# Output stage moved into the next tile's period, and the gate's row and column sums made on TensorE

### What is the reference?

```python
def _L0_conv_ref(x, ...):   # attention over the 16x16 pooled image, upsampled, projected, batch-normalised
    ...
def _L1_conv_ref(x, w1, b1, gn_gamma, gn_beta, w_dw, b_dw, w_pw, b_pw, w_fp, b_fp):
    ...
    gx = x.reshape(bg, cg, h, w)                       # 512 groups of 32 channels, 64 x 64 pixels
    x_h = gx.mean(axis=3, keepdims=True)
    x_w = gx.mean(axis=2, keepdims=True)
    cat = jnp.concatenate([x_h, jnp.transpose(x_w, (0, 1, 3, 2))], axis=2)
    hw = jnp.einsum('oc,bcln->boln', w1, cat) + b1[None, :, None, None]
    xh_g, xw_g = (hw[:, :, :h], hw[:, :, h:])
    gated = gx * jax.nn.sigmoid(xh_g) * jax.nn.sigmoid(jnp.transpose(xw_g, (0, 1, 3, 2)))
    x1 = (gated - mu) / jnp.sqrt(var + EPS) * gn_gamma[...] + gn_beta[...]   # mu, var over the pixels
    dw = lax.conv_general_dilated(gx, w_dw, ...)       # depthwise 3x3
    x2 = jnp.einsum('oc,bchw->bohw', w_pw, dw + b_dw) + b_pw[None, :, None, None]
    fm = jnp.abs(jnp.fft.rfft2(gx, norm='ortho')).mean(axis=-1)
    freq_feat = _bilinear_resize(fm, h, w)[:, None] * w_fp.sum(axis=1)[...] + b_fp[...]
    s1 = jax.nn.softmax(x1.mean(axis=(-2, -1)), axis=-1)
    s2 = jax.nn.softmax(x2.mean(axis=(-2, -1)), axis=-1)
    wts = jnp.einsum('bc,bchw->bhw', s1, x2) + jnp.einsum('bc,bchw->bhw', s2, x1)
    return (gx * jax.nn.sigmoid(wts[:, None] + freq_feat)).reshape(b, c, h, w)
...
x = x + _L0_conv_ref(_gn(x), ...)
x = x + _L1_conv_ref(_gn(x), ...)                      # x is (16, 1024, 64, 64) float32; _gn has 32 groups
```

### Which lines change?

The arguments, the tanh and the products of tile i-1 are now made in period i, between the row transforms. The mean is added by VectorE. The row reduction on VectorE (L981) and the column sums on GpSimd (L495, L501) are gone: the totals come from the additions (`accum_out`), the column sums from eight 512-wide products of the gate's weights with the tile (`column_gate`), the row sums from the row transform's result (`row_sums`). The gate by columns stays in the forming of the tile, the gate by rows is applied in the next period. The square sums are made by quarters, and several PSUM banks are given to other steps.

```diff
+    rsel = np.zeros((2, HH, 2, NG, 2, HH, 2))
+    for j in range(2):
+        for e in range(2):
+            for h in range(HH):
+                rsel[j, h, e, 2 * j + e, :, h, :] = np.array([[1, 1], [1, -1]]) / 16
+    c["row_sel"] = rsel.reshape(P, NG * 2 * 64)
...
+                    front_root(i + 1, 1 - u)
+
+            front_root(0, 0)
+            with pool.Fori(0, NT // 2 - 1) as pr:
...
+            def gate_columns(i, u):
+
+                act.wait_ge(vector_gate.sem, vector_gate.at(i, "cols"))
+                act.activation(SHW[u][:, 64:128], CS, ACT.Tanh, bias=half[:, 0:1],
+                               scale=0.5 / 64).then_inc(scalar_gate.done("sigc"), 1)
+
+            def gate_rows(i, u):
 
                 act.wait_ge(tensor_gate.sem, tensor_gate.at(i, "w1"))
-                act.activation(SHW[u], bank[7][:, 128:256], ACT.Tanh, bias=half[:, 0:1],
-                               scale=0.5).then_inc(scalar_gate.done("sig"), 1)
+                act.activation(SHW[u][:, 0:64], bank[7][:, 128:192], ACT.Tanh, bias=half[:, 0:1],
+                               scale=0.5).then_inc(scalar_gate.done("sigr"), 1)
...
@@ -620,6 +627,10 @@
                                    ACT.Copy).then_inc(scalar_turn.done(f"a{k}"), 1)
                     if k == 2 and before is not None:
                         frequencies(before)
+                    if k == 3:
+                        if before is not None:
+                            frequency_map(before)
+                        gate_columns(i, u)
                 edge = bank[2][:, TURN + P:2 * TURN].rearrange("p (t g) -> p t g", g=NG)
                 act.activation(TP[0:64, :, 33, :], edge[64:128, :], ACT.Copy).then_inc(scalar_turn.done("pad0"), 1)
...
@@ -668,43 +674,63 @@
...
+            def frequency_map(i):
+
+                act.wait_ge(tensor_back.sem, tensor_back.at(i, "fmap"))
+                if begun(i - 1):
+                    act.wait_ge(map_stored, 16 * (2 * i))
+                act.activation(MAP[:, 1], bank[6][:, 384:512], ACT.Copy).then_inc(scalar_spectrum.done("fmap"), 1)
...
+            def sigmoid(i, q):
+
+                act.wait_ge(tensor_back.sem, tensor_back.at(i, f"arg{q}"))
                 r = ARG_ROWS[q]
-                act.activation(SIG[r], SIG[r], ACT.Identity, bias=MEAN[u],
-                               scale=0.5).then_inc(scalar_back.done(f"mean{q}"), 1)
+                if begun(i - 1):
+                    act.wait_ge(stored[r], 16 * (i))
+                rows = SIG[r].rearrange("p (h w) -> p h w", w=W)
+                act.activation(rows if r < 2 else rows[:, ::-1, :], pair[0][:, :].rearrange("p (h w) -> p h w", w=W),
...
             def period(i, u, new=True):
+                back = begun(i - 1)
+                rows_done(i, 0)
+                gate_softmax(i)
+                rows_done(i, 1)
+                if back:
+                    sigmoid(i - 1, 0)
+                rows_done(i, 2)
+                if back:
+                    sigmoid(i - 1, 1)
+                rows_done(i, 3)
+                if back:
+                    sigmoid(i - 1, 2)
+                    sigmoid(i - 1, 3)
+                gate_rows(i, u)
+                nyquist(i)
+                squares(i, 0)
+                squares(i, 1)
                 gate_stats(i)
-                gate_softmax(i)
-                for k in range(4):
-                    rows_done(i, k)
+                squares(i, 2)
                 if new:
-                    front(i + 1, 1 - u)
-                spectrum(i, u, new)
+                    front(i + 1, 1 - u, 0)
+                squares(i, 3)
+                if new:
+                    for q in range(1, 4):
+                        front(i + 1, 1 - u, q)
+                root(i, 0)
+                root(i, 1)
                 group_sums(i)
                 if new:
-                    turned(i + 1, i)
+                    turned(i + 1, 1 - u, i)
                 else:
                     frequencies(i)
-                back(i)
-
...
 
-            def add_low(i, u, qs=range(4)):
-                if 0 in qs:
+            def add_low(i, u, q):
+                if q == 0:
                     dve.wait_ge(x_landed, 16 * (i + 1))
-                    if begun(i - 2):
-                        dve.wait_ge(vector_back.sem, vector_back.at(i - 2, "mul3"))
-                for q in qs:
-
-                    dve.wait_ge(tensor_front.sem, tensor_front.at(i, f"up{q}"))
-                    s = slice(q * 1024, q * 1024 + 1024)
-                    dve.tensor_tensor(natural_rows(X[u], q), XS[:, s].rearrange("p (h w) -> p h w", w=64),
...
-                dve.wait_ge(vector_front.sem, vector_front.at(i, "r64"))
-                dve.tensor_scalar(X[u], X[u], par[:, 6:7], par[:, 7:8], ALU.mult, ALU.add).then_inc(vector_front.done("gx"), 1)
-
...
+            def column_sums(i):
+                dve.wait_ge(tensor_gate.sem, tensor_gate.at(i, "cols"))
+                dve.tensor_reduce(CS, bank[4][:, :].rearrange("p (a w) -> p w a", w=W), axis=AX.X,
+                                  op=ALU.add).then_inc(vector_gate.done("cols"), 1)
...
+                dve.tensor_scalar(SHW[u][:, 64:128], SHW[u][:, 64:128], 0.5, 0.5, ALU.mult, ALU.add).then_inc(vector_gate.done("gatec"), 1)
+                dve.wait_ge(vector_gate.sem, vector_gate.at(i, "gatec"))
                 if begun(i - 1):
                     dve.wait_ge(tensor_back.sem, tensor_back.at(i - 1, "gsum"))
                 grid = X[u].rearrange("p (h w) -> p h w", h=64)
                 dve.tensor_tensor(ggrid, grid, SHW[u][:, 64:128].unsqueeze(1).to_broadcast([P, 64, 64]),
                                   op=ALU.mult).then_inc(vector_gate.done("t1"), 1)
 
+            def largest(i):
+                dve.wait_ge(tensor_gate.sem, tensor_gate.at(i, "lrow"))
+                dve.tensor_reduce(SM[:, 10:11], bank[7][:, 320:352], axis=AX.X, op=ALU.max,
+                                  negate=True).then_inc(vector_gate.done("max"), 1)
+
+            def row_sums(i):
+                dve.wait_ge(tensor_gate.sem, tensor_gate.at(i, "rows"))
+                dve.tensor_copy(RS, bank[7][:, 416:480]).then_inc(vector_gate.done("rows"), 1)
+
             def gate_rows(i, u):
-                dve.wait_ge(vector_gate.sem, vector_gate.at(i, "t1"))
+                dve.wait_ge(scalar_gate.sem, scalar_gate.at(i, "sigr"))
+                dve.tensor_scalar(SHW[u][:, 0:64], SHW[u][:, 0:64], 0.5, 0.5, ALU.mult, ALU.add).then_inc(vector_gate.done("gater"), 1)
...
+            def add_mean(i, u, q):
+                dve.wait_ge(vector_back.sem, vector_back.at(i, f"mul{q}"))
+                r = ARG_ROWS[q]
+                dve.tensor_scalar(SIG[r], SIG[r], 0.5, PAR[u][:, 2:3], ALU.mult,
+                                  ALU.add).then_inc(vector_back.done(f"mean{q}"), 1)
+
+            def outputs(i, u, between=None):
+                multiply(i, u, 0)
+                multiply(i, u, 1)
+                add_mean(i, u, 0)
+                multiply(i, u, 2)
+                add_mean(i, u, 1)
+                if between is not None:
+                    row_sums(between)
+                multiply(i, u, 3)
+                add_mean(i, u, 2)
+                add_mean(i, u, 3)
 
             def period(i, u, new=True):
 
-                if new:
-                    add_low(i + 1, 1 - u, range(2))
-                weights(i)
-                if new:
-                    add_low(i + 1, 1 - u, range(2, 4))
-                    sums(i + 1, 1 - u)
-                constant(i)
-                weight_map(i)
+                largest(i)
+                if begun(i - 1):
+                    outputs(i - 1, 1 - u, i)
+                else:
...
+                    row_sums(i)
+                gate_rows(i, u)
+                gate_small(i)
                 nyquist(i)
                 squares(i, 0)
                 squares(i, 1)
                 if new:
+                    add_low(i + 1, 1 - u, 0)
+                squares(i, 2)
+                if new:
+                    add_low(i + 1, 1 - u, 1)
+                squares(i, 3)
+                if new:
+                    add_low(i + 1, 1 - u, 2)
+                    add_low(i + 1, 1 - u, 3)
+                weights(i)
+                constant(i)
+                weight_map(i)
+                if new:
                     variance(i + 1, 1 - u)
                     normalise(i + 1, 1 - u)
-                    gate_input(i + 1, 1 - u)
-                squares(i, 2)
-                squares(i, 3)
-                if new:
-                    filter_mean(i + 1, 1 - u)
                 frequency_sum(i, 0)
                 frequency_sum(i, 1)
                 if new:
+                    filter_mean(i + 1, 1 - u)
+                    column_sums(i + 1)
                     gate_columns(i + 1, 1 - u)
-                frequency_map(i)
-                if new:
                     logits(i + 1)
-                    gate_rows(i + 1, 1 - u)
```

(146 more changed lines are left out.)

223 lines of the change are left out of this document (86 added, 137 removed).

### What did one profiled run look like?

The page is one execution under the profiler, slowest core; times in us unless marked ns, Lnnn a source line. Parts: engine busy times, 40 slices in busy tenths (PEclk is TensorE's granted clock), DMA queues, the critical chain, the costliest instruction groups (busy, mean ns, idle before and its releaser), DMA issues.

```text
span 9066.0 us, 133747 instructions
## 1 busy us (share of the span) xinstructions
PE 7070.6 (78%) x43910; PEld 5587.3 (62%) x43910; DVE 6304.8 (70%) x8715; ACT 5310.6 (59%) x6631; POOL 1558.1 (17%) x1194
## 2 busy tenths in 40 slices
PE   4777777776888788887888878888788888888887
PEld 3555555534666666666666666666666666666665
DVE  6666666567777777777777777777777777777776
ACT  4333333303666666666666666666666666666666
POOL 0000000012222222222222222222222222222221
PEclk7666666678888888888888888888888888888888
DMA  6333333234222222222222222222222222222222
GB/s 251 148 148 148 148 147 144 79 78 110 94 97 86 88 86 89 102 86 88 86 89 102 86 88 86 88 99 91 88 86 86 97 94 87 88 86 92 98 88 74
DMA packets 557431, 928.79 MB, mean 102 GB/s; under 512 B 423408, under 2 KB 457168, under 8 KB 524624
## 3 DMA queue, kind: packets, MB, share of 16 engines
q1 hardware_dynamic: 557280, 928.24, 28.7%
q0 software_dynamic: 112, 0.05, 0.0%
HBM read 614.67 MB, written 313.52 MB: 102 GB/s over the span
## 4 chain that ended last, share of the span: by engine, by line
issue 39%; PE 26%; POOL 16%; DVE 10%; ACT 3%; DMA 3%; SPq 2%; DVEq 0%; POOLq 0%; ACTq 0%
POOL arena L501 8%; POOL arena L495 7%; PE pair L1382 4%; PE pair L1408 4%; DVE arena L763 3%; PE pair L1489 3%; PE pair L1224 3%; DMA arena<-map_turn 2%; PE pair L1266 2%; PE pair L1270 2%; PE pair L1256 2%; PE pair L1245 1%; SPq L419 1%; PE pair L1229 1%; DVE arena L806 1%
## 5 line engine op out<-in xcount | busy, mean ns | idle before, releaser
L1382 PE MATMUL pair<-turn,arena 128*128 128x164 f32 x8192 | 1385.9, 324 | 297.9 <-ACT arena L618 297.9
L1382 PEld LDWEIGHTS pair<-turn,arena 128*128 128x128 f32 x8192 | 1262.9, 205 | 329.4 <-ACT arena L618 329.4
L1408 PEld LDWEIGHTS pair<-dft_row,arena 128*128 128x128 f32 x8192 | 1213.6, 235 | 204.4 <-ACT arena L681 186.9
L1408 PE MATMUL pair<-dft_row,arena 128*128 128x128 f32 x8192 | 1298.4, 324 | 2.6 <-ACT arena L625 1.5
L1489 PE MATMUL pair<-arena,argw 32*128 32x512 f32 x2048 | 743.3, 1108 | 632.4 <-DMA arena<-map_turn 524.9
L1144 DVE SCALAR_TENSOR_TENSOR arena<-arena 128x1024 f32<-128x1024 f32 x512 | 623.5, 1279 | 712.3 <-ACT arena L681 712.3
L976 DVE TENSOR_TENSOR arena<-arena,pair 128x1024 f32<-128x1024 f32 x512 | 624.2, 1219 | 520.8 <-PE pair L1358 509.6
L1438 PE MATMUL pair<-arena,dft_col 64*128 64x256 f32 (+1 forms) x8192 | 936.7, 378 | 0.0
L491 POOL TENSOR_TENSOR arena<-arena 128x1 f32<-128x1 f32 x127 | 69.6, 548 | 4726.2 <-DVE arena L1086 4726.2
L1489 PEld LDWEIGHTS pair<-arena,argw 32*128 32x128 f32 x2048 | 225.4, 304 | 980.7 <-DMA arena<-map_turn 556.6
L588 ACT ACTIVATE arena<-arena 128x4096 bf16<-128x4096 f32 x128 | 463.2, 3619 | 601.7 <-DVE arena L976 601.7
(11 more groups left out here) (215 smaller groups left out, 12474.5 us busy)
## 6 DMA issues: line engine op xcount, KB each, us to landing
arena<-in_x SPq DMA_DIRECT2D x256, 2048.0 KB, 7.7
out<-arena SPq DMA_DIRECT2D x512, 512.0 KB, 2.6
arena<-low SPq DMA_DIRECT2D x768, 68.0 KB, 2.1
low<-arena SPq DMA_DIRECT2D x96, 256.0 KB, 2.8
map_turn<-arena SPq DMA_DIRECT2D x256, 64.0 KB, 1.6
arena<-map_turn SPq DMA_DIRECT2D x1024, 16.0 KB
arena<-in_w_qkv_t SPq DMA_DIRECT2D x1, 3072.0 KB, 12.3
low<-arena SPq DMA_DIRECT2D x96, 32.0 KB, 2.7
```

Source lines behind the costliest of these rows:

```text
L1382: ins = mm(at_, X[u][:, (c0 + c) * P:(c0 + c + 1) * P], turn[:, :], start=True, stop=True)
L1408: ins = mm(bank[2 + 2 * (k % 2) + c // 4][:, (c % 4) * P:(c % 4 + 1) * P], data, dft_row[:, :], start=True, stop=True)
```

### How long did it take before?

| quantity of the profiled execution before | value |
|---|---|
| its own time; span in the trace | 9067.82 us; 9066.0 us |
| PE, DVE, ACT, POOL busy over the span | 78%, 70%, 59%, 17% |
| stretch 2300 to 8900 us, busy: PE, DVE, ACT, POOL | 5328.97, 4757.81, 4411.27, 1420.53 us |
| granted TensorE clock in that stretch | 0.85 |
| add of the low-resolution part, one quarter (L976, DVE) | 1219 ns |
| square and sum of a whole tile (L588, L599, ACT) | 3619, 3606 ns |
| load of ScalarE's table, before the root and before the tanh | 1283 ns each, once a period each |
| the wait of the arguments (L1489, PE) for the map's DMA | 502.1 us in 123 waits |

### What was predicted before the run?

No engine is full; the order of waits sets the period. Fills near 40 us plus 23.3 us make about 63.3 us, 8.7 longer than 54.6; over 128 tiles 1,120 us more, hence 10,210 us, range 9,750 to 10,600.

### Faster or slower?

Change in run time: +17.5%.

The changed kernel took 10668.19 us (median of four runs, 10662.63 to 10700.98), beside 9084.44 us for the kernel before on the same chips: a ratio of 1.1753, 95% interval 1.1721 to 1.1785. The forecast was 10,210 us in a range of 9,750 to 10,600. The direction was right; the size was too small and the result lies just above the range.

The account below looks back on a forecast made before the run.

Parts of the forecast that it names:

- The additions come later, and the fills with them: Row transform to fills: additions wait for old tile's products, mean, row gate (12 us); begin near 24 us, end near 33.
- the path from the row transform to the fills: First part of the period: fills begin near 40 us after the row transform, where they began at 29.0.
- the rest of the period: Fills to next row transform: 5.7 + 7.0 + 5 + 4.8 + 0.8, near 23.3 us instead of 25.5.
- can add to it: TensorE idle before the row transform, 3.72 us for eight products when cold: possible extra, not in the sum.
- The column sums cost their full length: Between fills and row transform: eight 512-wide products on TensorE, about 0.88 us each, 7.0 us in all.
- The wait for the logits' input: Before the row transform, TensorE waits for VectorE's logits' input, made only after the tanh and column gate (4.43 us).
- The work taken away: Row reduction, GpSimd's sums, map DMA wait, ScalarE's mean: partly on the path; what replaces them is longer.
- The prediction's case for a faster kernel: Additions overlap old output, column gate's wait hidden: TensorE's 43.7 us plus 8 bound 52.5 us, about 8,830 us; faster 0.07.

### Why the prediction had the direction right and the size too small

**The main cause.** A tile can't enter its row transform before it has been formed, normalised and turned, so the time of a period is one round of a chain over all engines, and the change put more on this chain than it took off. In the stretch from the row transform to the next fill it let the next tile's additions stand behind the old tile's output: 45.0 us instead of 29.0. The stretch from the fill to the next row transform, from which the arguments and their wait were taken, had to pay for that, and it became only 2.9 us shorter (22.6 instead of 25.5), because two new pieces filled it: 7.0 us of column sums on TensorE, and VectorE's order of the gate by columns ahead of the logits' input, with the low TensorE clock that this wait leaves behind. Taking these two away gives back 0.161 of the loss of 0.175. With seven of the eight column-sum products left out the kernel took 9918.54 us, with the logits' input first 9900.96 us, with both 9216.84 us, 1.4% above the kernel before; the changed kernel took 10668.19 us. In the kernel with both edits the first stretch is still 43.0 us, and the second only 12.8. These prices are those of removing one thing from the changed kernel. They are not shares that exclude others: putting the output stage back, with all else kept, also won time (10007.15 us), but with the logits' input first as well it came only to 9807.43 us.

**The additions come later, and the fills with them: right in kind, mis-sized.** The prediction said that the next tile's additions stand behind the old tile's products, mean and gate by rows, and that fills begin near 40 us after the row transform instead of 29.0. The trace after has 45.0. This is the step that failed: the path from the row transform to the fills, put at 40 us, takes 45.0 in the period shown and 43.9 on average, while the rest of the period came out as forecast (22.6 us; 23.3 was forecast). The prediction had the first product about 6 us behind the row transform's start, the additions from 24 to 33 and 7 us more to the fills, summed TensorE's part at full clock, and left the low clock without a price, as something that "can add to it". The rows of the trace after, VectorE (DVE) and TensorE (PE):

```profile
6008.35 1.28 DVE L1163 SCALAR_TENSOR_TENSOR arena<-arena 128x1024 f32<-128x1024 f32 x1 [8.12 <-ACT arena L693]
...
6023.88 0.22 PE L1395 MATMUL pair<-upmat,arena 96*128 96x128 bf16 x1
...
6026.50 1.21 DVE L998 SCALAR_TENSOR_TENSOR arena<-arena,pair 128x1024 f32<-128x1024 f32 x1
...
6028.33 3.43 PE L1488 MATMUL pair<-arena,dft_col 64*128 64x256 f32 x16
...
6035.27 5.19 PE L1504 MATMUL pair<-shifts,arena 128*128 128x128 f32 x30
6035.47 1.22 DVE L998 SCALAR_TENSOR_TENSOR arena<-arena,pair 128x1024 f32<-128x1024 f32 x1 [0.71 <-PE pair L1395]
```

The first product (L1163) starts 8.5 us behind the row transform's start at 5999.83, the additions (L998) run from 26.7 to 36.9 where 33 was forecast as their end, and the fill follows 8.2 us later. The low clock is in three places of this path. Row transforms 0 and 1 took 6.18 us, and 3.84 us where the logits' input came first: 2.3 us, nearly all by which the first product is late. The last column transform (L1488) took 3.43 us at a granted clock of 0.55, and the products of the map (L1504) 5.19 us at 0.66. In a period of the same trace in which both ran at full clock they took 1.97 and 3.57 us:

```profile
5801.27 6.46 PE L1462 MATMUL pair<-dft_row,arena 128*128 128x128 f32 x32
...
5828.01 1.22 DVE L998 SCALAR_TENSOR_TENSOR arena<-arena,pair 128x1024 f32<-128x1024 f32 x1
5829.83 1.97 PE L1488 MATMUL pair<-arena,dft_col 64*128 64x256 f32 x16
...
5835.38 3.57 PE L1504 MATMUL pair<-shifts,arena 128*128 128x128 f32 x30
5835.58 1.22 DVE L998 SCALAR_TENSOR_TENSOR arena<-arena,pair 128x1024 f32<-128x1024 f32 x1 [0.71 <-PE pair L1395]
...
5843.34 5.27 PE L1416 MATMUL pair<-turn,arena 128*128 128x164 f32 x36 [1.53 <-DVE arena L1024]
```

There the additions took 8.8 us instead of 10.2, and the fill came 42.1 us behind the row transform's start; without the slow row transforms it would be near 40, as forecast. The first two column transforms are slow too (5.56 us at a granted clock of about 0.65), but the additions don't wait for that: the upsampling products behind them (L1395) are done at 6024.1, and VectorE, busy with the gate by rows and the squares, adds only at 6026.50.

The share of the row transforms is shown by an experiment: 4.46 us of products that nobody reads, put in the wait, raised the clock in the row transforms from 0.57 to 1.00 and made the kernel faster, from a ratio of 1.1753 to 1.1457, 2.1 us per period. The other two shares are read from these rows; no run changed them alone. The Trainium skill, "TensorE: Matmul & The Clock Gate", section "Part 1: The HAM clock gate", says that "the default state is throttled, and activity releases the throttle"; that run agrees, with 1.00 where TensorE had been kept busy and 0.57 where it had waited. Other rows do not fit it as simply (the last section).

**The column sums cost their full length: right.** The forecast was 7.0 us per tile for the eight products, from the pace of 164-column ones. The trace has 7.03 us, and leaving seven of them out won 5.8 us per period. That TensorE was idle in many places did not pay for them, because they were put where the chain runs through TensorE: the last fills, and so the row transform, wait behind them.

**The wait for the logits' input: right, at its length.** The prediction had column sums, fill copy, table load and tanh, gate by columns and logits' input one behind the other. The trace shows VectorE waiting 3.90 us for the tanh, then 4.42 us of gating, and TensorE idle for 4.8 us until the input is there. From the first fill to the row transform it is 22.6 us; 23.3 was forecast. What it put no price on is that the wait costs more than it lasts: reordering two small operations won 5.9 us per period (0.0829 of 9060.52 us over 128 tiles), while the wait was 4.8 us and 1.3 us of waiting for ScalarE's copy stay. Averaged over the periods of the two traces, 3.8 us of the gain lie in the stretch with the wait and 2.1 us in the part behind it, where nothing was edited.

**The work taken away does not show in the time.** GpSimd's sums, VectorE's row reduction and ScalarE's mean are gone (VectorE adds the mean now), busy time fell from 6304.8 to 5811.5 us on VectorE and from 5310.6 to 5063.3 us on ScalarE, and both idle more in a longer run. What this work alone was worth is not known: no run put it back by itself.

**What TensorE's total says: more than its share.** The prediction's case for a faster kernel was that 43.7 us of TensorE's work plus 8 would bound a period of 52.5 us (the two add up to 51.7). But 43.7 us is the work of the kernel before, 5328.97 us over 122 tiles, without the column sums that the change adds. The changed kernel has 6709.95 us over 123 tiles, 54.6 us per tile at the clock it was granted: more than the 54.1 us that a whole period took before. The share of the span, 79% against 78%, hides this, because the period grew with the work. Of the 10.9 us more, 7.0 are the column sums.

**The move itself: a trade.** In the kernel before, the arguments waited 4.1 us for the map's DMA. Moved into the next period they find the map there; but the products then free the tile's buffer late, and the upsampling products come only after the row transforms, since the arguments have taken their PSUM banks. With the output stage back, fills began after 32.5 us instead of 45.0, and the second part took 28.9 us instead of 22.6. Which of buffer, banks and VectorE's list holds the additions most was not separated.

Where the remaining 1.4% with both edits comes from, and why the clock falls in the column transforms and the products of the map, was not tried.

### What carries over to other kernels?

In a software pipeline, follow one tile round the whole chain and put new work where the engine waits for something that isn't on it; idle shares of an engine don't say where that is. Count an engine's busy time per tile with the new work in it before its share is called room. Look in an in-order list for small operations that another engine waits for and that stand behind a long one they don't need: here exchanging two helper calls was worth 7% of the time. Price a new wait of TensorE with its aftermath, the matmuls behind it at the lower clock, and compare a wait removed with the one that comes up behind it, as the map's DMA did here.

### What did the runs show of the hardware that was not expected?

Busy time and the clock do not go together one to one. In the kernel with the output moved back TensorE was busy for 5.40 us without a gap on the arguments (32-row operands) and the granted clock stayed at 0.50, with 0.56 in the row transform behind it:

```profile
6075.60:6081.00 5.40, 5.40 (x18) 1.72 (x17) 2.07 (x2) 3.12 (x3) 0.00 (x0) 0.50 0.18 40
6081.00:6084.90 3.90, 3.90 (x24) 3.86 (x23) 3.90 (x5) 1.33 (x2) 0.00 (x0) 0.56 0.33 134
...
6095.20:6102.30 7.10, 7.10 (x66) 6.08 (x65) 6.33 (x8) 5.43 (x9) 0.00 (x0) 1.00 0.82 295
```

The same kernel's column transforms, behind row transforms without arguments between them, ran at 1.00. In the changed kernel, behind arguments and small products, they ran at about 0.65 in the period shown, though TensorE had been busy for 4.01 of the 4.70 us before them. What makes the difference was not isolated by any run.
